# Routing by match and replace, plan row by TensorE, tile transfers on two queues, gathers by place

### What is the reference?

```python
xn = layernorm(x)                                    # x: 4 x 1024 x 128
a  = softmax(where(col <= row + 1, -1e9, (xn Wq + bq)(xn Wk + bk)^T / sqrt(128))) (xn Wv + bv) Wo + bo
t  = rmsnorm(xn) * norm_scale
g  = t gate_w^T + gate_b                             # 32 experts
vals, idx = top_k(g, 4); w = softmax(vals)
f  = sum over the token's 4 experts e of  w_e * (swiglu(t W1_e + b1_e) W2_e + b2_e)
out = x + a + f
```

### What was edited?

Membership of a token in an expert comes from replacing the top four logits by a mark, where before their indices were expanded into one-hot rows; slots and places come from an eight-wide maximum of masked values. The plan is turned into five rows by TensorE and copied by VectorE. The zero rows behind each expert's slots are written half by SyncE and half by ScalarE. The second row load of each pair is issued by ScalarE; results are stored four tiles at a time, and the wait for a store is one store behind, with none at the end of a round. Gathers go by place (the token's first, second, third and fourth tile) and each waits for the last tile that its four rows need, which is worked out on the chip. Tables and weights of the third stage are made between rounds of the second, the start of the output rows moves behind the second stage, and the sums are spread over the attention.

```diff
+        def pad_rows_behind(eng, e0, e1):
+
+            eng.wait_ge(planned, 1)
+            eng.wait_ge(pool_const, PAD_READY)
+            pad_reg = [eng.alloc_register(f"pad_reg{n}") for n in range(PADS)]
+            with eng.Fori(e0 // PADS, e1 // PADS) as t:
+                eng.reg_load(pad_reg, pad_at[0:1, bass.ds(t * PADS, PADS)])
+                for r in pad_reg:
+                    eng.dma_start(slots[bass.ds(eng.snap(r, min_val=0, max_val=DUMMY - P), P), :], pad_rows[:])\
+                       .then_inc(padded, 16)
+
+        slots_v = slots.rearrange("(b p) d -> b p d", p=P)
+
+        def load_rows(eng, half_reg, pair, i, row, need):
+
+            eng.reg_alu(half_reg, need, 1, ALU.max)
+            eng.wait_ge(dispatched, half_reg)
+            eng.dma_start(xg[:, 2 * pair + i, :], slots_v[bass.ds(eng.snap(row, min_val=0, max_val=BLOCKS_END), 1), :, :]
+                          .rearrange("b p d -> (b p) d")).then_inc(rows_in[pair], 16)
 
         @block.sync
...
-            sp.wait_ge(planned, PLAN_ROWS)
-            sp.dma_start(plan_dram.rearrange("(q p) c -> p q c", p=P), plan[:]).then_inc(plan_out, 16)
-            sp.wait_ge(plan_out, 16)
-            sp.dma_start(plan_row[:], plan_dram.rearrange("(a n) c -> a (n c)", a=1)).then_inc(plan_back, 16)
-            sp.wait_ge(plan_back, 16)
-            sp.sem_inc(tiles_done, U)
...
+            pad_rows_behind(sp, 0, E // 2)
+
+            sp.wait_ge(plan_back, 2)
+
+            sp.sem_inc(tiles_done, U - 4)
+            sp.sem_inc(kept[GROUPS - 1], 16)
...
             def step(it, q, weights, rows):
                 sp.wait_ge(y_done, it * NP + q + 1 + HS)
-                keep(it, q)
+                if q % 2:
+                    g = q // 2
+                    sp.dma_start(ys_v[:, bass.ds(it * U + 4 * g, 4), :], ye[:, 4 * g:4 * g + 4, :]).then_inc(kept[g], 16)
+                if weights:
+                    load_weights(q)
                 if rows:
-                    load_rows((q + ROWS_AHEAD) % NP, row_reg[2 * q], row_reg[2 * q + 1], need_reg[q])
-                if weights:
-                    load_weights(2 * q, expert_reg[2 * q])
-                    load_weights(2 * q + 1, expert_reg[2 * q + 1])
-
-            def landed(it, q):
-                sp.wait_ge(kept[q], 16 * it + 16)
-                sp.sem_inc(tiles_done, 2)
+                    load_rows(sp, half_reg, (q + ROWS_AHEAD) % NP, 0, row_reg[q], need_reg[q])
+                if q % 2:
+
+                    landed(it, (q // 2 - 1) % GROUPS)
+
+            def landed(it, g):
+                sp.wait_ge(kept[g], 16 * it + 16)
+                sp.sem_inc(tiles_done, 4)
 
             with sp.Fori(0, LOOPS - 1) as it:
-                first = it * (PLAN_COLS * U) + 2 * PLAN_COLS * ROWS_AHEAD
-                sp.reg_load(expert_reg, plan_row[0:1, bass.ds(it * (PLAN_COLS * U) + PLAN_COLS * U, U, PLAN_COLS)])
-                sp.reg_load(row_reg, plan_row[0:1, bass.ds(first + 1, U, PLAN_COLS)])
-                sp.reg_load(need_reg, plan_row[0:1, bass.ds(first + PLAN_COLS + 2, NP, 2 * PLAN_COLS)])
+                sp.reg_load(row_reg, plan_of(ROW0, it * NP + ROWS_AHEAD, NP))
+                sp.reg_load(need_reg, plan_of(NEED, it * NP + ROWS_AHEAD, NP))
+                sp.reg_load(e0_reg, plan_of(E0, it * NP + NP, NP))
+                sp.reg_load(e1_reg, plan_of(E1, it * NP + NP, NP))
                 for q in range(NP):
                     step(it, q, True, True)
...
-            for t in range(TILES):
-                if t % BT == 0:
-                    pool.wait_ge(placed, t // BT + 1)
-                if t == 0:
-                    pool.wait_ge(planned, PLAN_NEEDED)
-                    pool.wait_ge(tiles_done, pool.value_load(needed[0:1, 0:1], min_val=U, max_val=U + SLOT_TILES))
-                if t == TILES - BT // 2:
-                    pool.wait_ge(tiles_done, pool.value_load(needed[0:1, 1:2], min_val=U, max_val=U + SLOT_TILES))
-                if t >= RING // K:
-                    pool.wait_ge(summed, t - RING // K + 1)
+
+            need_reg = [pool.alloc_register(f"need_reg{n}") for n in range(K * HALVES // 2)]
+            tiles_reg = pool.alloc_register("tiles_reg")
+            pool.wait_ge(last_known, 5)
+            for i, (k, h) in enumerate(FETCHES):
+                if i % len(need_reg) == 0:
+                    pool.reg_load(need_reg, needed[0:1, i:i + len(need_reg)])
+                pool.reg_alu(tiles_reg, need_reg[i % len(need_reg)], 1, ALU.max)
+                pool.wait_ge(tiles_done, tiles_reg)
+                if 4 * i >= RING:
+                    pool.wait_ge(summed, 4 * i + 4 - RING)
                 pool.sem_inc(pool_go, 1)
-                for n in range(K * t, K * t + K):
-                    pool.indirect_dma_start(fetched_row(n), None, ys, bass.IndirectOffsetOnAxis(back[:, n:n + 1], 0))\
-                        .then_inc(fetched[t], 16)
+                for j in range(4):
+                    n = K * (4 * h + j) + k
+                    pool.indirect_dma_start(fetched_row(4 * i + j), None, ys, bass.IndirectOffsetOnAxis(back[:, n:n + 1], 0))\
+                        .then_inc(fetched[i], 16)
...
+            def plan_to_row():
+                pe.wait_ge(planned, PLAN_ROWS)
+                for c in range(PLAN_COLS):
+                    at = big[0:1, 1, 512 + P * c:512 + P * c + P] if c < 4 else big[0:1, 1, 0:P]
+                    last = pe.matmul(at, plan[:, c:c + 1], ident[:], start=True, stop=True)
+                last.then_inc(plan_ps, 1)
...
             rms_rows(3)
-            start_output(0)
+            pad_rows_behind(act, E // 2, E)
             keep_ranks(1)
-            start_output(1)
             keep_ranks(2)
-            start_output(2)
             keep_ranks(3)
-            start_output(3)
 
...
+            def pairs(i0, i1):
+                with act.Fori(i0, i1) as it:
+                    act.reg_load(row_reg, plan_of(ROW1, it * NP + ROWS_AHEAD, NP))
+                    act.reg_load(need_reg, plan_of(NEED, it * NP + ROWS_AHEAD, NP))
+                    for q in range(NP):
+                        step(it, q + 1)
+                        load_rows(act, half_reg, (q + ROWS_AHEAD) % NP, 1, row_reg[q], need_reg[q])
...
+            pairs(0, 4)
+            act.wait_ge(weighing, 2)
+            act.activation(dlt[:], dlt[:], ACT.Exp).then_inc(weighing, 1)
+            act.activation(lg[:], lg[:], ACT.Exp).then_inc(weighing, 1)
+            pairs(4, LOOPS - 1)
...
+            for r in range(BATCHES):
+                start_output(r)
...
+            def members(r):
+
+                rows = slice(BT * r, BT * r + BT)
                 dve.wait_ge(top_done, 2 * BT * r + BT)
+                dve.tensor_copy(needles[:, :, 0:K], mx[:, rows, 0:K]).then_inc(route, 1)
+                dve.wait_ge(route, ROUTE * r + 1)
                 dve.sem_inc(dve_go, 1)
...
+                    dve.match_replace(hit[:, j, :], needles[:, j, :], lg[:, BT * r + j, :], HIT).then_inc(top_done, 1)
...
+                dve.tensor_scalar(member[:, rows, :], hit[:], HIT, None, ALU.is_equal).then_inc(route, 1)
...
+            def plan_in_row():
+                dve.wait_ge(plan_ps, 1)
+                dve.tensor_copy(plan_row[:, 0:4 * P], big[0:1, 1, 512:1024]).then_inc(plan_back, 1)
+                dve.tensor_copy(plan_row[:, 4 * P:5 * P], big[0:1, 1, 0:P]).then_inc(plan_back, 1)
...
+                step(dve.tensor_tensor(key[:, rows, :], key[:, rows, :], member[:, rows, :], ALU.mult))
+                dve.sem_inc(dve_go, 1)
+                for t in range(BT * b, BT * b + BT):
+                    step(dve.max(key_top[:, t, :], key[:, t, :]), t == BT * b + BT - 1)
+                step(dve.tensor_scalar(back_f[:, rows, :], key_top[:, rows, 0:K], -1.0, BIG, ALU.mult, ALU.add), False)
+                step(dve.tensor_scalar(back[:, SPREAD * b:SPREAD * b + SPREAD].rearrange("p (j k) -> p j k", k=K),
+                                       key_top[:, rows, 0:K], -1.0, BIG, ALU.mult, ALU.add))
...
+            def sums(i0, i1):
+
+                for i in range(i0, i1):
+                    k, h = FETCHES[i]
+                    if i == 0:
+                        dve.wait_ge(picking, 4 * BATCHES)
+                        dve.wait_ge(base_done, TILES)
+                    upto(dve, summed, 4 * FETCHES.index((k - 1, h)) + 4 if k else 0)
+                    if i == i0:
+
+                        upto(dve, acc_done, n_acc[0])
+                        upto(dve, b2_added, n_bias[0])
+                    dve.wait_ge(fetched[i], 16 * 4)
+                    for j in range(4):
+                        t = 4 * h + j
+                        dve.scalar_tensor_tensor(xs[:, t, :], fetched_row(4 * i + j), wk[:, t, k:k + 1], xs[:, t, :],
+                                                 ALU.mult, ALU.add).then_inc(summed, 1)
+                n_sum[0] = 4 * i1
 
...
+            def pairs(it):
+                n = NP if it + 1 < LOOPS else NP - 1
```

(285 more changed lines are left out.)

200 lines of the change are left out of this document (75 added, 125 removed).

### What does the profiler show before the change?

One profiled execution on the slowest core, in us unless ns is written; L12 is line 12 of the kernel. 1 busy time (PEld: TensorE's weight loads), 2 busy tenths in 40 slices (PEclk: granted clock), 3 DMA queues, 4 the chain that ended last, 5 costly groups with the idle time before them and its releaser, 6 DMA issues. The chain is left out here.

```text
span 648.1 us, 9803 instructions
## 1 busy us (share of the span) xinstructions
PE 367.9 (57%) x2200; PEld 312.0 (48%) x2201; DVE 291.0 (45%) x976; ACT 197.9 (31%) x494; POOL 268.3 (41%) x282
## 2 busy tenths in 40 slices
PE   5377304553555446352546455456799699797800
PEld 3266204552455446352546455455486576565700
DVE  6858931432433323232434334146424736337385
ACT  2078242221322222121223222133544343443300
POOL 2277577777771000000000000007777712778773
PEclk9556565687977767677877867589899999798955
DMA  8991427463836344252616254355111100212132
GB/s 246 400 348 59 140 68 231 132 198 116 233 97 178 97 120 139 80 147 73 179 42 177 80 141 118 103 141 142 49 54 54 49 14 17 61 54 66 53 81 61
DMA packets 96141, 78.35 MB, mean 121 GB/s; under 512 B 12626, under 2 KB 86771, under 8 KB 95988
## 3 DMA queue, kind: packets, MB, share of 16 engines
q1 hardware_dynamic: 87924, 61.27, 31.8%
q0 software_dynamic: 8192, 16.79, 8.4%
HBM read 44.39 MB, written 33.62 MB: 120 GB/s over the span
## 5 line engine op out<-in xcount | busy, mean ns | idle before, releaser
L448 POOL DMA_INDIRECT tt<-ys,back x64 | 74.8, 1169 | 284.9 <-SPq L344 240.3
L431 POOL DMA_INDIRECT slots<-tt,pos x128 | 127.5, 996 | 64.5 <-issue 37.2
L663 PE MATMUL big<-prob,wx 128*128 128x128 f32 x640 | 111.9, 332 | 43.4 <-issue 43.4
L663 PEld LDWEIGHTS big<-prob,wx 128*128 128x128 f32 x640 | 103.3, 245 | 45.4 <-issue 45.4
L652 PE MATMUL big<-ident,xg 128*128 128x128 f32 x160 | 41.2, 348 | 142.0 <-DMA xg<-slots 141.9
L842 ACT ACTIVATE prob<-big,bias_s 128x256 f32<-128x256 f32 x80 | 37.9, 473 | 261.3 <-PE big L652 261.3
L1215 DVE TENSOR_SCALAR prob<-big,b_s 128x128 f32<-128x128 f32 x160 | 55.3, 346 | 102.6 <-PE big L663 101.9
L1225 DVE SCALAR_TENSOR_TENSOR probT<-prob 128x256 f32<-128x256 f32 x80 | 34.1, 426 | 137.7 <-issue 107.9
L652 PEld LDWEIGHTS big<-ident,xg 128*128 128x128 f32 x160 | 23.1, 176 | 150.9 <-DMA xg<-slots 131.4
L448 POOL DMA_INDIRECT fetched_s<-ys,back x64 | 61.7, 964 | 19.5 <-issue 19.5
L673 PE MATMUL mid<-w_s,probT 128*128 x320 | 62.6, 329 | 2.1 <-ACT ye L854 1.3
(11 more groups left out here) (179 smaller groups left out, 457.4 us busy)
## 6 DMA issues: line engine op xcount, KB each, us to landing
wx<-w SPq DMA_DIRECT2D x160, 128.0 KB, 2.2
ys<-fetched_s SPq DMA_DIRECT2D x4, 2560.0 KB, 20.1
xg<-slots SPq DMA_DIRECT2D x160, 64.0 KB, 2.0
ys<-ye SPq DMA_DIRECT2D x80, 128.0 KB, 2.0
slots<-pad_rows SPq DMA_DIRECT2D x33, 64.0 KB
xs<-x SPq DMA_DIRECT2D x4, 512.0 KB, 4.5
w_s<-w SPq DMA_DIRECT2D x1, 2048.0 KB, 9.6
slots<-tt,pos POOLq DMA_INDIRECT x128, 2.4
```

Source lines behind the costliest of these rows:

```text
L431: pool.indirect_dma_start(slots, bass.IndirectOffsetOnAxis(pos[:, n:n + 1], 0), tt[:, n // K, :], None).then_inc(scattered[h], 16)
L448: pool.indirect_dma_start(fetched_row(n), None, ys, bass.IndirectOffsetOnAxis(back[:, n:n + 1], 0))\
L663: last = pe.matmul(big[:, pair % 2, at:at + P], wx[:, 2 * pair + i, P * w:P * w + P], xgT[:, pair % 2, P * i:P * i + P], start=True, stop= ...
```

### How long did it take before?

| what | before |
|---|---|
| measured, median of 3 | 647.93 us (645.78 to 652.7) |
| profiled execution: its time, its span | 650.97 us, 648.1 us |
| busy: PE, DVE, ACT, POOL | 367.9, 291.0, 197.9, 268.3 us |
| POOL: scatters L431, gathers L448 | 127.5 us, 74.8 + 61.7 us |
| mean granted clock of TensorE | 0.769 |
| TensorE idle before the row transposes L652, waiting for row loads | 141.9 us |

### What was predicted before the run?

The second stage, paced by SyncE's queue, was taken to bound the kernel: ten rounds 252 us against 361, about 15 us less ahead, so its end near 325; 161 us for the last stage gave 485 us, range 445 to 525.

### Faster or slower?

The kernel now needs 11.5% less time.

| what | before | after |
|---|---|---|
| measured, median of 4 | 648.22 us (645.78 to 652.7) | 574.39 us (571.81 to 576.65) |
| ratio to before, 95% interval | | 0.8853 (0.8792 to 0.8914) |
| profiled execution: its time, its span | 650.97, 648.1 us | 574.6, 572.8 us |
| first transposes of the second stage | 99.6 us | 75.2 us |
| start of the attention | 451.7 us | 409.3 us |

The account below looks back on a forecast made before the run.

Parts of the forecast that it names:

- the end of the second stage near 325 us: Second stage, with the shorter path ahead of it: ends 125 us earlier, near 325 us instead of 451.
- a pair falls to about 2.84 - 0.43 - 0.33 = 2.08 us: SyncE's queue, second stage: one row load (0.43 us) and half of the stores leave each pair's 2.84 us.
- the 8.6 that the forecast gave to register loads: End of each second-stage round: SyncE still loads 32 registers, some 8.6 us, no longer behind a drain.
- the 2.08 and 25.2 that were forecast for the queue: SyncE's queue, second stage: 2.08 us a pair; a round is 8 x 2.08 + 8.6 = 25.2 us.
- The other case: Second stage: ScalarE's row loads delay activations, pairs take 4 us, rounds 40, about 655 us; slower at all: chance 0.02.
- The start: Ahead of the second stage: half of 19.66 us of zero rows and two plan transfers leave, about 15 us.
- The last stage: Behind the second stage: attention about 134 us, start of output rows about 12, sums about 15, making 161 us.

### Why the prediction missed the time

**The direction was right, the size was not.** 485 us with a range of 445 to 525 was forecast, 574.39 us measured. The forecast put the end of the second stage near 325 us, and it came at 409.3: 84 of the 89 us. The main cause is a loop through the row loads, which held a pair of tiles at 3.22 us where 2.08 was forecast.

**The step that failed: "a pair falls to about 2.84 - 0.43 - 0.33 = 2.08 us".** It took the pair for as long as SyncE's queue needs to issue its transfers, and took away what no longer stands there. The queue did get shorter, but a second limit stood close to it. These rows of the second stage after the change, over all engines in order of time (start, duration, engine, line), show the other one:

```profile
235.73 0.44 PE L707 MATMUL big<-ident,xg 128*128 128x128 f32 x2 [0.73 <-DMA xg<-slots]
...
236.89 0.36 ACT L915 COPY ye<-mid 128x256 f32<-128x256 f32 x1
237.43 0.41 SPq L371 DMA_DIRECT2D ys<-ye  x1
238.02 0.90 SPq L351 DMA_DIRECT2D wx<-w  x2
...
239.18 0.33 SPq L307 DMA_DIRECT2D xg<-slots  x1
...
241.74 0.44 PE L707 MATMUL big<-ident,xg 128*128 128x128 f32 x2 [1.88 <-DMA xg<-slots]
```

They are one loop. ScalarE copies out a pair's results (236.89), SyncE sees that, stores, loads the weights of a later pair and only then asks for the rows of the pair six further on (239.18). Those rows are what TensorE waits for at 241.74, just two transposes after the one at 235.73. Six pairs of lead look like much, but transposes run three pairs ahead of the last product, and ScalarE copies a pair's results out one step late: of the six only two are left for the copy, the queue and the landing. 1.5 us + 1.9 us + 2.6 us is 6.0 us for two pairs: 3.0 us a pair. The round shown is the quickest; in the slowest the same loop takes 7.5 us (transposes at 300.81 and 308.35). The change took 0.76 us a pair from the queue and, by putting the weights ahead of the rows, put 1.1 us into this loop. So a pair in the middle of a round took 3.22 us on average over rounds two to nine, after 2.90 us before. Eight such pairs are 25.8 of a round's 33.6 us; the other 7.8 us are near the 8.6 that the forecast gave to register loads. So the mis-sized term is the pair.

**Shown by taking the loop away.** With the rows asked for eight pairs ahead, and nothing else changed but the last round's loads, the kernel took 508.75 us against 574.39, TensorE's wait for rows fell from 57.3 us to 8.9, a pair took 2.28 us on average (2.12 in the quickest round) and a round 25.9, beside the 2.08 and 25.2 that were forecast for the queue. That is 66 of the 89 us. Of the rest, the attention there starts at 338.7 us, 14 behind the forecast, and takes 168.1 us to the end, 7 more than forecast. With the rows ahead of the weights again, as before the change, and the lead left at six, the kernel took 556.83 us and a pair 2.73: even in the old order the loop stays above 2.08 us.

**The register loads.** The forecast counted SyncE's 32 as 8.6 us a round and held that the other engines' 16 would fit beside. They are not free, and did not fit: without those of TensorE and VectorE the kernel took 551.15 us, without ScalarE's too 544.42, and with SyncE's halved as well 524.64; without ScalarE's alone 571.92, next to nothing. In all of these kernels a pair in the middle of a round still took 3.21 to 3.31 us. Even the quickest of them is slower than the kernel with a longer lead and all its register loads: they were not the main cause. The forecast also gave nothing to VectorE's table work between the rounds: VectorE is busy for 153.06 us in the second stage, 124.39 before, and in one round such work stands for 3.1 us, from 244.88, ahead of its next step for a pair. No run took that work out.

**The other case.** Activations held up by row loads in ScalarE's queue, pairs of 4 us and rounds of 40, were named as the way to a slower kernel. Rounds of 40 us instead of 25.2 add 148 us to 485, so that case sums to 633 us and not to the 655 that were given; measured are pairs of 3.22 us and rounds of 33.6.

**The start: right in direction, sized too small.** Zero rows on two queues and the plan through TensorE were forecast at 15 us; the first transposes came 24.4 us earlier (99.6 to 75.2). The zero rows took 9.74 us of SyncE's queue instead of 19.66. They also began at 53.83 us instead of 62.27, as what they wait for was ready 8.4 us earlier; the forecast had no term for that.

**The last stage: the sum came out.** 161 us were forecast behind the second stage; 163.5 were measured, 196.4 before. Before, the last gather was issued at 637.7 us and the chain ran through it; after, at 516.7, some 53 us before the end, which is set by the attention and its sums. That the place of the gathers, and not the spread sums, made the most of these 32.9 us was read from the traces alone; no run parts the two. The agreement is in part luck: the mean granted clock of TensorE in this stage was 0.92 and not 0.86, and its 844 matmuls took 134.58 us instead of 142.36, for which the forecast had no term.

**What made the measured 74 us,** then: the start (24.4 us of the span), the second stage (18.0 us) and the last stage (32.9 us). In the second stage a round lost 2.6 us (36.1 to 33.6) although its pairs became slower, so what fell is the time at its end, where the kernel before waited for its stores. That this wait is the reason there, and the gathers' place in the last stage, was read from the traces; no run puts either back alone.

**Balancing the queues.** The Trainium skill (Perfetto Trace Analysis, DMA Optimizations) suggests that where descriptor generation is the bottleneck, spreading DMAs over the engines that can issue them may help. The trace agrees once the loop was opened (2.28 us a pair with SyncE and ScalarE sharing the row loads and eight pairs of lead), and not before it was (3.22 against 2.90).

### What carries over to other kernels?

When a queue is busy from end to end, look for the loop that lies just under it before pricing its relief: which event allows a load to be issued, and how many steps of the consumer lie between that event and the use. Count a prefetch's lead from the event that triggers it to the instruction that waits, not by its name. And when a stop is removed and the time stays, look which wait has grown.

### What did the runs show of the hardware?

**Tables loaded in every round.** ScalarE's activations have tables loaded ahead of some of them (ACT_TABLE_LOAD in the profile). ScalarE's loop is split in two after the change, with exponentials between. In each of the five rounds of the second loop it loads tables twice; one such round's start:

```profile
257.47 1.28 ACT L903 ACT_TABLE_LOAD   x1 [4.83 <-issue]
258.77 0.47 ACT L903 ACTIVATE prob<-big,bias_s 128x256 f32<-128x256 f32 x1
...
259.26 1.28 ACT L909 ACT_TABLE_LOAD   x1
260.55 0.42 ACT L909 ACTIVATE prob<-prob 128x256 f32<-128x256 f32 x1
```

The trace has 14 table loads of 1,283 ns after the change, 3 before: 11 x 1.28 = 14.1 us more of ScalarE's time. The Trainium skill (ScalarE activation tables: per-element evaluation and per-set limits, Table sets in the compiler and the runtime) says that table loads are placed per block; the trace agrees, in that the body of the second loop carries both loads into every round. What they cost the kernel was not measured apart.

**Register loads.** 16 registers from the plan's row stopped ScalarE for 4.83 us (0.30 us each, the idle time at 257.47 in the rows above); with these loads left out it is idle for 2.2 us at this place, waiting for TensorE's transposes. TensorE stood for 4.3 us for its 16 before the change (43.4 us over ten rounds).
